# One routed-expert and gated-feed-forward layer on one core: register loads, two-part q copies and the second layer norm moved between engines

## The chip, the core and the metric

The kernel runs on one core of one Trainium2 chip. The metric is the device time of one launch in microseconds; the median of three runs is taken. The core has five instruction queues that run side by side and wait for each other by semaphores: the matrix engine (PE), the vector engine (DVE), the scalar engine (ACT), GpSimd (POOL) and the queue that starts transfers (SP).

## The reference

There are 1024 tokens of width 256 (x), one token id each, and four experts whose gate, up and down weights are all the same 256 x 256 matrix `ctx[e]`. The expert of a token is its id divided by 3125, at most 3.

```python
h  = layernorm(x)
y  = (silu(h @ ctx[e].T) * (h @ ctx[e].T)) @ ctx[e].T      # e = expert of the token
x1 = x + y
h2 = layernorm(x1)
def bit_linear(a, w, b):
    scale = 127 / max(|a|, per token)                       # activations rounded to 8 bits
    a_dq  = round(a * scale) / scale
    gamma = mean(|w|);  w_dq = clip(round(w / gamma), -1, 1) * gamma   # weights -1, 0, 1
    return a_dq @ w_dq.T + b
out = x1 + bit_linear(silu(bit_linear(h2, gate_w, gate_b)) * bit_linear(h2, val_w, val_b), out_w, out_b)
```

The feed-forward part widens 256 to 1024 (gate and value) and comes back to 256.

## The kernel before

The tokens are sorted by expert on the chip, and handled in that order in eight tiles of 128, in four pairs. A counting sort on DVE and PE gives `token_at`; POOL gathers the eight tiles of x by it (`gather(t)`, line 322) and scatters the eight result tiles at the end (line 329). Most tiles belong to one expert. PE reads the expert of each tile (line 1006) and the three tiles that hold a border between experts (line 1012) into registers, since these numbers pick the weights. Between the register loads `warm` issues dummy products (line 855) whose result nobody reads.

**First part, the expert layer.** For each pair b: DVE takes statistics of two tiles (`stats1`, line 667), POOL raises variance to the power -1/2 (`make_rstd`, line 336), DVE normalises the even tile (`norm1_even`, lines 677 and 680) and ACT the odd one (`norm1_odd`, line 464); PE transposes both (`transpose_h`, line 865), ACT copies them out of PSUM (`copy_ht`, line 430), PE multiplies by the expert's weights (`product`, line 877), ACT takes silu (line 440), DVE multiplies by the product itself (`make_gu`, line 685), PE transposes (`transpose_g`), ACT copies, PE projects (`project`, line 909 or 915), and DVE adds to x (`add_y`, line 747, or 753 at borders). There are two further entries for the tiles that hold a border. `ADDED` and `X1_READY` count these additions.

**The weights of the feed-forward part** are reduced to -1, 0, 1 meanwhile, in pieces: ACT sums absolute values (`sum_weights`, line 452), PE sums over partitions (`total_weights`, line 925), DVE makes gamma (`make_gamma`), ACT finds the sides (`find_side`, line 458), and DVE writes a quarter of a matrix (`quantise(i, c)`, line 582).

**Second part, per pair.** DVE takes statistics again (`stats2_`), POOL makes `rstd2`, DVE and ACT normalise, DVE finds the largest absolute value and from it the scale (`find_scale`, lines 699 to 705), ACT rounds (`round_h2`, line 475), and POOL writes the scale in three bfloat16 parts with other numbers into a matrix `coef` (`coefficients`, lines 371 to 383). PE transposes the rounded values and `coef` (`transpose_q`, lines 936 and 939; the second result is called ct), and ACT copies both out (`copy_qt`, lines 480 and 482).

**Third part, per tile j.** Two halves c of gate and value products (`gate_value(j, c)`, line 955, and the bias as one more product with `coef_t`, line 959); ACT takes silu (line 530), DVE multiplies (`make_hid`, line 788), finds the largest value (line 798) and the scale, POOL rounds (line 411), PE transposes (`transpose_hidden`, line 968), ACT copies to `hid_t` (line 537), PE makes the output product (`output`, line 979), and DVE finishes the tile (`finish`, line 794).

Nothing reorders instructions: every engine runs its own list in the order in which it is written, and the order of these lists is what the change edits. A PE loop over j issues `gate_value(j + 2, 0)`, `transpose_hidden(j)`, `gate_value(j + 2, 1)`, `output(j)`.

## Time and profile before

| | us |
|---|---|
| runs | 99.62, 97.49, 99.49 (median 99.49) |
| time of the profiled execution | 97.09 |
| its span on the core | 95.3 |
| busy: PE, DVE, ACT, POOL | 70.7, 68.9, 53.2, 45.1 |

The time of an execution holds 1.8 us beside the span. Busy times are averages over stages: the engines take turns in being the one that is waited for. The page's line of the granted clock has one digit per 2.4 us of the span, 9 for the full one.

### The profile page before, as it was taken

What the parts mean: (1) busy time and instruction counts of PE and PEld (TensorE: products, weight loads), DVE (VectorE), ACT (ScalarE), POOL (GpSimd) and SP (SyncE); (2) the same over time, 40 slices, a digit from 0 to 9 for tenths busy, and PEclk for the clock granted to TensorE, in tenths of its full rate; (3) what the DMA queues carried; (4) which work ended last, traced back from release to release, by engine and by line L of the source; (5) the groups of instructions that cost most, each with busy time, mean ns of one, the idle gap of its engine ahead of it and who ended that gap; (6) DMA issues with size and microseconds to landing.
All of it is one profiled execution on the core that took longest, in us unless ns stands there. A gap on an engine that the chain in (4) does not pass through costs nothing.

```text
span 95.3 us, 1425 instructions
## 1 busy us (share of the span) xinstructions
PE 70.7 (74%) x406; PEld 43.8 (46%) x410; DVE 68.9 (72%) x199; ACT 53.2 (56%) x82; POOL 45.1 (47%) x86
## 2 busy tenths in 40 slices
PE   0124778696989999995429880999999999994710
PEld 0112124483869998884212320525555454553600
DVE  0384795554485948887499999999667999799620
ACT  5044982445769559026464546359959547295500
POOL 7006778382020040020773766088846587762470
PEclk9999999999999999999996699759999999999999
DMA  2799499368600001000000000000010101011031
GB/s 49 199 392 363 107 194 387 77 83 275 249 7 0 0 0 7 3 0 0 0 3 3 0 7 0 0 0 0 3 55 0 60 2 55 0 55 55 0 110 55
DMA packets 3599, 6.81 MB, mean 71 GB/s; under 512 B 1672, under 2 KB 2056, under 8 KB 3592
## 3 DMA queue, kind: packets, MB, share of 16 engines
q1 hardware_dynamic: 2680, 4.53, 16.1%
q0 software_dynamic: 768, 2.10, 6.8%
q10 hardware_dynamic: 144, 0.10, 0.4%
q8 instruction: 3, 0.05, 0.2%
q14 instruction: 4, 0.03, 0.1%
HBM read 5.65 MB, written 1.05 MB: 70 GB/s over the span
## 4 chain that ended last, share of the span: by engine, by line
PE 45%; DVE 22%; issue 14%; ACT 9%; POOL 2%; DMA 2%; POOLq 1%; SPq 0%; DVEq 0%; ACTq 0%
PE bank L877 8%; PE bank L955 7%; PE bank L979 7%; PE bank L855 6%; PE bank L909 4%; ACT hid_t L537 4%; DVE hid L788 3%; PE bank L885 3%; PE bank L959 3%; DVE hid_max L798 3%; DVE x_sb L747 2%; DMA consts_sb<-table 2%; PE bank L865 2%; DVE stats L667 2%; PE bank L968 2%
## 5 line engine op out<-in xcount | busy, mean ns | idle before, releaser
L955 PE MATMUL bank<-w_q,qt 128*128 128x512 bf16 x60 | 17.3, 413 | 4.4 <-DVE hid L788 2.9
L530 ACT ACTIVATE gate_act<-bank,deq 128x512 f32<-128x512 f32 x16 | 11.0, 688 | 12.6 <-PE bank L959 11.3
L336 POOL TENSOR_TENSOR rstd<-var_eps,minus_half 128x2 f32<-128x2 f32 x8 | 6.0, 749 | 19.4 <-DVE var_eps L673 19.3
L788 DVE SCALAR_TENSOR_TENSOR hid<-bank,deq,gate_act 128x512 f32<-128x512 f32 x16 | 11.7, 745 | 2.5 <-ACT gate_act L530 2.5
L411 POOL TENSOR_SCALAR hid<-hid,scale_h 128x1024 f32<-128x1024 f32 x7 | 8.0, 1149 | 9.2 <-DVE scale_h L803 9.2
L322 POOL DMA_INDIRECT x_sb<-x,token_at x8 | 8.1, 1018 | 7.0 <-DVE token_at L624 5.1
L877 PE MATMUL bank<-ctx_sb,ht 128*128 x32 | 9.6, 451 | 1.7 <-ACT ht L430 1.7
L955 PEld LDWEIGHTS bank<-w_q,qt 128*128 128x128 bf16 x64 | 5.8, 103 | 9.8 <-DVE hid L788 3.4
L329 POOL DMA_INDIRECT out<-result,token_at x8 | 8.0, 999 | 4.3 <-DVE result L794 3.5
L798 DVE TENSOR_REDUCE hid_max<-hid 128x1 f32<-128x1024 f32 (+1 forms) x8 | 9.2, 1153 | 0.3
L582 DVE SCALAR_TENSOR_TENSOR w_q<-w_sb,neg_half,side 128x512 bf16<-128x512 f32 x12 | 8.6, 745 | 0.4 <-ACT side L458 0.4
L909 PE MATMUL bank<-ctx_sb,gt 128*128 x32 | 7.8, 387 | 1.3 <-ACT gt L446 1.3
L979 PE MATMUL bank<-w_q,hid_t 128*128 128x256 bf16 x56 | 7.4, 276 | 1.8 <-ACT hid_t L537 1.3
L877 PEld LDWEIGHTS bank<-ctx_sb,ht 128*128 128x128 f32 x32 | 6.9, 225 | 3.5 <-issue 2.4
L537 ACT ACTIVATE hid_t<-bank,unlift 128x1024 bf16<-128x1024 f16 x7 | 7.8, 1108 | 1.2 <-PE bank L968 1.2
L452 ACT ACTIVATE w_abs<-w_sb 128x1024 bf16<-128x1024 f32 x6 | 6.3, 1050 | 3.7 <-DMA w_sb<-gate_t 3.6
L458 ACT ACTIVATE side<-w_sb,half 128x1024 bf16<-128x1024 f32 x6 | 6.7, 1142 | 2.0 <-DVE inv_gamma L577 2.0
L667 DVE BATCH_NORM_STATS2 stats<-x_sb 128x6 f32<-128x256 f32 x16 | 6.1, 415 | 2.3 <-DMA x_sb<-x,token_at 2.3
L440 ACT ACTIVATE gu<-bank 128x512 f32<-128x512 f32 (+1 forms) x6 | 3.4, 561 | 7.3 <-PE bank L877 5.5
L855 PE MATMUL bank<-pairs_sb 128*128 128x384 f16 x13 | 6.3, 498 | 1.5 <-issue 1.4
L464 ACT ACTIVATE h<-x_sb,shift,rstd 128x256 f32<-128x256 f32 x8 | 4.6, 593 | 4.7 <-DVE shift L677 4.7
L979 PEld LDWEIGHTS bank<-w_q,hid_t 128*128 128x128 bf16 x56 | 5.0, 98 | 4.2 <-issue 3.0
(116 smaller groups left out, 132.1 us busy)
## 6 DMA issues: line engine op xcount, KB each, us to landing
w_sb<-gate_t SPq DMA_DIRECT2D x2, 512.0 KB, 4.6
w_sb<-val_t SPq DMA_DIRECT2D x2, 512.0 KB, 6.1
ctx_sb<-ctx_t SPq DMA_DIRECT2D x2, 512.0 KB, 5.1
w_sb<-out_t SPq DMA_DIRECT2D x2, 512.0 KB, 5.8
eyes_sb<-eyes SPq DMA_DIRECT2D x1, 128.0 KB, 4.9
x_sb<-x,token_at POOLq DMA_INDIRECT x8, 5.1
out_b_sb<-out_b SPq DMA_DIRECT2D x1, 128.0 KB, 4.1
out<-result,token_at POOLq DMA_INDIRECT x8, 2.6
```

Of the source, the lines that this page charges most:

```text
L322: pool.indirect_dma_start(out=x_sb[:, t, :], out_offset=None, in_=x[:, :], in_offset=bass.IndirectOffsetOnAxis(ap=token_at[:, t:t + 1], ax ...
L530: act.activation(gate_act[:, j % 2, c * 512:(c + 1) * 512], gv_ps[2 * c], ACT.Silu, scale=deq[:, j, 0:1]).then_inc(gate_made, 1)
L537: act.activation(hid_t[:, m % 2, :, :], hidt_ps[m % 2], ACT.Identity, bias=unlift[:, :]).then_inc(hidt_made, 1)
L582: dve.scalar_tensor_tensor(w_q[:, i, part], w_sb[:, i, part], neg_half[:, i:i + 1], side[:, i, part], ALU.is_lt, ALU.min).then_inc(w_q_mad ...
L667: dve.bn_stats(st[:, t, :], x_sb[:, t, :]).then_inc(chain, 1)
L788: dve.scalar_tensor_tensor(hid[:, j % 2, part], gv_ps[2 * c + 1], deq[:, j, 1:2], gate_act[:, j % 2, part], ALU.mult, ALU.mult).then_inc(h ...
L798: dve.tensor_reduce(to, hid[:, j % 2, part], AXIS_X, ALU.max, apply_absolute_value=True).then_inc(done, 1)
L855: pe.matmul(p_ps[0][:, 0:3 * P], ones16, pairs_sb[:, :], start=True, stop=True)
L877: last = pe.matmul(p_ps[n % 2][:, j * F:(j + 1) * F], ht[:, k, t, :], ctx_sb[:, expert[t], k, :], start=(k == 0), stop=(k == KD - 1))
L909: last = pe.matmul(y_ps[m % 2][:, s, :], gt[:, of % 2, (fb * 2 + s) * P:(fb * 2 + s + 1) * P], ctx_sb[:, expert[2 * of + s], fb, :], start ...
L955: pe.matmul(gv_ps[2 * c + i], qt[:, j, k, :], gate_val[i][:, k, c * 512:(c + 1) * 512], start=(k == 0), stop=False)
L979: last = pe.matmul(o_ps(j), hid_t[:, j % 2, k, :], w_out[:, k, :], start=(k == 0), stop=(k == KH - 1))
```

## The change

It edits the order of the lists, and some of what they hold.

- PE: the first `total_weights` goes behind two register loads; the last border's register is loaded after the first transposes; two dummies go behind `total_weights(1)`, one behind `transpose_h(0)` and two behind `transpose_h(1)`, the last three into another bank.
- SP: the first half of ctx is sent for at `token_made` and no longer when the first gathered tile is there. POOL: gather 4 goes behind the first `rstd`.
- DVE: a new order of `quantise`, `stats1` and `make_gu`; for the last two pairs the statistics of the second layer norm go behind the first and second tile's scales, and their `norm2_even` goes to ACT (`norm2_both`) and the shifts to POOL (`make_shift2`).
- POOL: `coefficients(0)` goes ahead of `make_rstd2(1)`; those of pairs 2 and 3 come one tile apart.
- `transpose_q` signals its two results apart (`qt_done`, `ct_done`), `ct_ps` lies in bank 0, and `copy_qt` and `gate_value` wait for each by itself. `transpose_q(2)` and `transpose_q(3)` go behind `output(1)` and `output(3)`. Output products use one bank until tile 5 (before: until tile 3).

```diff
@@ sync
-            sp.wait_ge(x_in[0], 16)
             for i in range(2):
+                sp.wait_ge((token_made, x_in[0])[i], (1, 16)[i])
                 sp.dma_start(ctx_sb[:, 2 * i:2 * i + 2, :, :], ctx_t[:, 2 * i:2 * i + 2, :, :]).then_inc(ctx_in[i], 16)
@@ gpsimd
+            def make_shift2(b):
+                pool.wait_ge(rstd2_made, b + 1)
+                for t in range(2 * b, 2 * b + 2):
+                    last = pool.tensor_scalar(shift2[:, t:t + 1], mean_var2[:, t, 0:1], rstd2[:, t:t + 1], -1.0,
+                                              ALU.mult, ALU.mult)
+                last.then_inc(shift2_made, 1)
...
             make_rstd2(0)
-            make_rstd2(1)
             pool.wait_ge(gamma_made, 6)
             pool.wait_ge(made, 10)
             coefficients(0)
+            make_rstd2(1)
             coefficients(1)
-            make_rstd2(2)
-            make_rstd2(3)
...
+                if j == 0:
+                    make_rstd2(2)
+                    make_shift2(2)
                 if j == 1:
                     coefficients(2)
+                    make_rstd2(3)
+                    make_shift2(3)
+                if j == 2:
                     coefficients(3)
@@ scalar
+            def norm2_both(b):
+                norm(2 * b, rstd2, shift2, shift2_made, h2_even_made)
+                norm2_odd(b)
...
                                        bias=unlift[:, :]).then_inc(hidt_made, 1)
-                        if j in (3, 4):
-                            copy_qt(j - 1)
                 if j == 0:
                     copy_qt(1)
                 if j == 1:
-                    norm2_odd(2)
-                    norm2_odd(3)
+                    norm2_both(2)
                 if j == 2:
-                    for t in range(4, TILES):
-                        round_h2(t)
+                    round_h2(4)
+                    round_h2(5)
+                    norm2_both(3)
+                if j == 3:
+                    copy_qt(2)
+                    round_h2(6)
+                    round_h2(7)
+                if j == 5:
+                    copy_qt(3)
@@ vector
-            stats1(2)
             make_gu(0)
-            norm1_even(2)
-            quantise(1, 0)
+            stats1(2)
+            quantise(1, 1)
+            norm1_even(2)
+            quantise(1, 2)
+            make_gu(1)
             stats1(3)
-            make_gu(1)
+            quantise(1, 3)
             norm1_even(3)
-            quantise(1, 1)
...
+            quantise(2, 0)
             add_y(1)
-            quantise(2, 0)
             quantise(2, 1)
+            quantise(2, 2)
             add_y(2)
@@ tensor
                 output(j)
+                if j in (1, 3):
+                    transpose_q((j + 3) // 2)
```

Three places of the lists are spoken of below. **DVE, between the last `make_gu` of the expert layer's first five entries (line 685, 256 wide) and the border additions.** Before:

```order
L685 TENSOR_TENSOR gu<-gu,bank 128x256 [waits silu_made]
L747 SCALAR_TENSOR_TENSOR x_sb<-bank,mask,x_sb 128x256 [waits y_done]
L747 SCALAR_TENSOR_TENSOR x_sb<-bank,mask,x_sb 128x256
L582 SCALAR_TENSOR_TENSOR w_q<-w_sb,neg_half,side 128x512 [waits side_made] x2
L753 ISA [waits y_added,y_done]
```

and now:

```order
L708 TENSOR_TENSOR gu<-gu,bank 128x256 [waits silu_made]
L605 SCALAR_TENSOR_TENSOR w_q<-w_sb,neg_half,side 128x512 [waits side_made]
L772 SCALAR_TENSOR_TENSOR x_sb<-bank,mask,x_sb 128x256 [waits y_done]
L772 SCALAR_TENSOR_TENSOR x_sb<-bank,mask,x_sb 128x256
L605 SCALAR_TENSOR_TENSOR w_q<-w_sb,neg_half,side 128x512 [waits side_made] x2
L778 ISA [waits y_added,y_done]
```

One more quarter of the output weights is written ahead of the border additions, and it stands ahead of `add_y(1)`.

**DVE, from the scale of the second pair to the first tile's `make_hid`** (names: h is the normalised input, `scale_x` its scale, hid the hidden values). Before:

```order
L705 RECIPROCAL scale_x<-step_x 128x2 [waits scale_chain]
L747 SCALAR_TENSOR_TENSOR x_sb<-bank,mask,x_sb 128x256 [waits y_added,y_done]
L747 SCALAR_TENSOR_TENSOR x_sb<-bank,mask,x_sb 128x256
L582 SCALAR_TENSOR_TENSOR w_q<-w_sb,neg_half,side 128x512 [waits side_made] x2
L747 SCALAR_TENSOR_TENSOR x_sb<-bank,mask,x_sb 128x256 [waits y_added,y_done]
L747 SCALAR_TENSOR_TENSOR x_sb<-bank,mask,x_sb 128x256
L667 BN_STATS stats<-x_sb 128x6 [waits y_added] x2
L670 BN_AGGR mean_var<-stats 128x2 [waits ln2_chain] x2
L673 TENSOR_SCALAR var_eps<-mean_var 128x2 [waits ln2_chain]
L667 BN_STATS stats<-x_sb 128x6 [waits y_added] x2
L670 BN_AGGR mean_var<-stats 128x2 [waits ln2_chain] x2
L673 TENSOR_SCALAR var_eps<-mean_var 128x2 [waits ln2_chain]
L788 SCALAR_TENSOR_TENSOR hid<-bank,deq,gate_act 128x512 [waits gate_made] x2
```

and now:

```order
L728 RECIPROCAL scale_x<-step_x 128x2 [waits scale_chain]
L772 SCALAR_TENSOR_TENSOR x_sb<-bank,mask,x_sb 128x256 [waits y_added,y_done]
L772 SCALAR_TENSOR_TENSOR x_sb<-bank,mask,x_sb 128x256
L605 SCALAR_TENSOR_TENSOR w_q<-w_sb,neg_half,side 128x512 [waits side_made]
L809 SCALAR_TENSOR_TENSOR hid<-bank,deq,gate_act 128x512 [waits gate_made] x2
```

Two additions (one `add_y`), one quarter of weights and the statistics of two pairs have left this place.

**PE, from the output product of tile 3 to the first half of tile 6.** Before, q of the last pair (`transpose_q(3)`) came in the pass j = 2, so nothing stood here:

```order
L979 MATMUL bank<-w_q,hid_t 128x256 [waits hidt_made,result_made]
L979 MATMUL bank<-w_q,hid_t 128x256 x7
L955 MATMUL bank<-w_q,qt 128x512 [waits qt_made,hid_made]
L955 MATMUL bank<-w_q,qt 128x512 x3
```

and now:

```order
L1006 MATMUL bank<-w_q,hid_t 128x256 [waits hidt_made,result_made]
L1006 MATMUL bank<-w_q,hid_t 128x256 x7
L959 MATMUL bank<-eyes_sb,h 128x128 [waits h2_rounded,ct_made,qt_made]
L959 MATMUL bank<-eyes_sb,h 128x128 x3
L964 MATMUL bank<-eyes_sb,coef 128x128 [waits coef_made]
L964 MATMUL bank<-eyes_sb,coef 128x128
L979 MATMUL bank<-w_q,qt 128x512 [waits qt_made,hid_made]
L979 MATMUL bank<-w_q,qt 128x512 x3
```

The transposes stand directly ahead of the product that reads their copy. Between output product 1 and tile 4 it is the same.

## Rows read from the trace of the kernel before

**Rows 1.** The page: the granted clock in 40 slices.
```profile
PEclk9999999999999999999996699759999999999999
```

**Rows 2.** Windows of PE: stretch in us, its length, busy (instructions), granted clock.
```profile
18.00:22.00 4.00, 3.62 (x9) 1.00 0.54 90
...
46.00:48.00 2.00, 0.29 (x5) 1.00 0.00 0
48.00:50.00 2.00, 0.56 (x4) 1.00 0.02 4
...
52.00:54.00 2.00, 2.00 (x10) 0.50 0.01 4
...
57.00:60.00 3.00, 0.46 (x3) 1.00 0.00 0
...
62.00:64.00 2.00, 2.00 (x6) 0.50 0.00 0
```

**Rows 3.** Chain of work that ended last, early part: start, length, what.
```profile
18.38 3.78 PE bank L877 x8
...
23.78 2.00 PE bank L877 x8
```

**Rows 4.** Timeline, start of the expert layer: start, length, engine, line, what.
```profile
10.66 0.50 PE L855 MATMUL bank<-pairs_sb 128*128 128x384 f16 x1 [0.17 <-issue]
...
11.75 1.41 DVE L582 SCALAR_TENSOR_TENSOR w_q<-w_sb,neg_half,side 128x512 bf16<-128x512 f32 x2
```

**Rows 5.** The gathers of x, line 322: duration min/median/max in ns, first and last start; landing.
```profile
L322 POOL DMA_INDIRECT x_sb<-x,token_at x8: 946/984/1192, 7.6 to 20.4; - x8
...
DMA to landing us min/median/max: 3.1/5.1/6.9
```

**Rows 6.** Timeline, statistics of the last pair to its transposes.
```profile
25.99 0.76 DVE L667 BATCH_NORM_STATS2 stats<-x_sb 128x6 f32<-128x256 f32 x2 [1.42 <-DMA x_sb<-x,token_at]
...
27.07 0.68 DVE L685 TENSOR_TENSOR gu<-gu,bank 128x512 f32<-128x512 f32 x1
...
28.16 0.60 ACT L464 ACTIVATE h<-x_sb,shift,rstd 128x256 f32<-128x256 f32 x1 [0.78 <-DVE shift L677]
...
29.21 0.60 PE L865 MATMUL bank<-eyes_sb,h 128*128 128x128 f32 x4
```

**Rows 7.** Timeline, additions of the expert layer and second layer norm.
```profile
36.65 0.88 DVE L747 SCALAR_TENSOR_TENSOR x_sb<-bank,mask,x_sb 128x256 f32<-128x256 f32 x2 [0.38 <-PE bank L909]
...
44.48 0.17 DVE L705 RECIPROCAL scale_x<-step_x 128x2 f32<-128x2 f32 x1
...
45.79 0.69 POOL L336 TENSOR_TENSOR rstd<-var_eps,minus_half 128x2 f32<-128x2 f32 x1 [3.17 <-DVE var_eps L673]
...
46.43 0.22 POOL L371 CAST coef<-scale_x 128x24 bf16<-128x24 f32 x1
...
46.71 0.60 ACT L464 ACTIVATE h<-x_sb,shift,rstd 128x256 f32<-128x256 f32 x1 [0.94 <-DVE shift L677]
...
47.81 0.22 POOL L383 CAST coef<-scale_r 128x8 bf16<-128x8 f32 x1
...
48.41 0.69 ACT L480 ACTIVATE qt<-bank,unlift 128x512 bf16<-128x512 f16 x1 [1.10 <-PE bank L939]
```

**Rows 8.** Timeline, first tile of the feed-forward part.
```profile
49.73 0.81 PE L955 MATMUL bank<-w_q,qt 128*128 128x512 bf16 x3 [1.36 <-ACT coef_t L482]
...
50.84 1.89 PE L955 MATMUL bank<-w_q,qt 128*128 128x512 bf16 x4
...
54.91 1.22 DVE L798 TENSOR_REDUCE hid_max<-hid 128x1 f32<-128x1024 f32 x1
```

**Rows 9.** Timeline, PE from the transposes of the last q to tile 6.
```profile
71.09 0.39 PE L936 MATMUL bank<-eyes_sb,h 128*128 128x128 f16 x4
...
72.75 1.05 PE L979 MATMUL bank<-w_q,hid_t 128*128 128x256 bf16 x8
...
77.73 1.03 PE L955 MATMUL bank<-w_q,qt 128*128 128x512 bf16 x4
```

More of the change, by code:

```diff
@@ L385, in _ @@
             pool.wait_ge(token_made, 1)
-            for t in range(5):
+            for t in range(4):
                 gather(t)
@@ L389, in _ @@
             make_rstd(0, var_eps, rstd, var_ready, rstd_made)
+            gather(4)
             gather(5)
@@ L467, in norm1_odd @@
             def norm1_odd(b):
-                norm_odd(b, rstd, shift, shift_made, h_odd_made)
+                norm(2 * b + 1, rstd, shift, shift_made, h_odd_made)
             def norm2_odd(b):
-                norm_odd(b, rstd2, shift2, shift2_made, h2_odd_made)
+                norm(2 * b + 1, rstd2, shift2, shift2_made, h2_odd_made)
+            def norm2_both(b):
+                norm(2 * b, rstd2, shift2, shift2_made, h2_even_made)
+                norm2_odd(b)
             def round_h2(t):
@@ L480, in copy_qt @@
                 act.activation(qt[:, pair(b), :, :].rearrange("p j k t -> p (j k t)"),
[L481 to L482 removed]
+                               qt_ps.rearrange("p j k t -> p (j k t)"), ACT.Identity,
+                               bias=unlift[:, :]).then_inc(qt_made, 1)
+                act.wait_ge(ct_done, b + 1)
+                act.activation(flat(coef_t[:, pair(b), :]), flat(ct_ps), ACT.Copy).then_inc(ct_made, 1)
             sum_weights(0, 0)
@@ L756, in _ @@
             add_y(0)
-            quantise(1, 2)
-            quantise(1, 3)
             make_gu(2)
@@ L773, in _ @@
             stats2_(1)
+            add_y(4)
             norm2_even(1)
             find_scale(1)
-            add_y(4)
-            quantise(2, 2)
+            add_y(5)
             quantise(2, 3)
-            add_y(5)
-            stats2_(2)
-            stats2_(3)
             def make_hid(j, c):
@@ L851, in _, with warm @@
         def _(pe):
-            def warm(count):
+            def warm(count, i=0):
                 for _ in range(count):
-                    pe.matmul(p_ps[0][:, 0:3 * P], ones16, pairs_sb[:, :], start=True, stop=True)
+                    pe.matmul(p_ps[i][:, 0:3 * P], ones16, pairs_sb[:, :], start=True, stop=True)
             def transpose_h(b):
@@ L999, in _, with load_expert, load_edge @@
             pe.wait_ge(made, 6)
-            total_weights(0)
             pe.wait_ge(expert_made, 2)
             expert = []
+            edge = []
+            def load_expert(t):
+                expert.append(pe.value_load(expert_of[0:1, t:t + 1], min_val=0, max_val=E - 1))
+            def load_edge(i):
+                edge.append(pe.value_load(edge_tile[0:1, i:i + 1], min_val=0, max_val=TILES - 1))
             for t in range(TILES):
                 warm(1)
-                expert.append(pe.value_load(expert_of[0:1, t:t + 1], min_val=0, max_val=E - 1))
-            warm(1)
-            total_weights(1)
-            edge = []
-            for i in range(E - 1):
-                warm(1)
-                edge.append(pe.value_load(edge_tile[0:1, i:i + 1], min_val=0, max_val=TILES - 1))
-            warm(1)
+                load_expert(t)
+                if t == 1:
+                    total_weights(0)
+            for i in range(2):
+                warm(1)
+                load_edge(i)
+            total_weights(1)
+            warm(2)
             pe.wait_ge(eyes_in, 16)
             transpose_h(0)
+            warm(1, 1)
+            load_edge(2)
             pe.wait_ge(ctx_in[0], 16)
```

44 lines of the change are left out of this document (24 added, 20 removed).

## The prediction

> **What bounds the kernel now.** I read the page first, then the windows of PE with the granted clock, then the chain that ended last, then the timeline of each engine around the places that the change edits. Its busy times stand in the table above: PE 70.7 us and DVE 68.9 us, near three quarters of the span both, so neither is the bound throughout; the question is who is waited for in which stretch. Three stretches matter.
>
> (a) Up to about 31 us the expert layer waits for its own input chain: gathers, statistics, powers on POOL. PE's products run slow at first: eight of them take 3.78 us, eight of the same form later 2.00 us [rows 3]. That ratio is 1.2 against 2.4 GHz. The column of the granted clock reads 1.00 there [rows 2], so for the start the pace of the rows is the evidence, not the column. The rise came between these two groups, after PE had run the first group and the transposes behind it without a pause.
>
> (b) From 31 to 43 us PE is full, and the critical piece leads from `add_y(1)` over the border additions into the second layer norm [rows 7]. Then PE starves: it is busy 0.29 us of 2 from 46 to 48 us and 0.56 of 2 from 48 to 50, and the clock that follows is half, 0.50 in 52 to 54 us; it starves again, 0.46 of 3 us from 57 to 60, and is at 0.50 in 62 to 64 [rows 2]; the page's line has 66 and 75 there and 9 everywhere else [rows 1]. In both holes DVE is the one that is waited for: it does additions, weights, statistics and norms while the first tile's products lie ready.
>
> (c) From 65 us on PE runs without gaps, some 4.1 us per tile: output(2) begins at 72.75 and the first half of tile 6 at 77.73, which is a full pass (4.1) and an output product (0.88) [rows 9].
>
> **The change part by part.** I carry the difference "after minus before" from landmark to landmark; a bold number is the difference reached there, a bold number called a step is one term.
>
> *Start.* The register loads with their dummies go at one per 0.50 + 0.17 = 0.67 us [rows 4]; two of them now stand ahead of `total_weights(0)`, which so comes some 0.8 later (two loads, 1.3, less some 0.5 that it used to wait for its own input). The first quantise follows it 0.8 later; one quantise (1.41 / 2 = 0.70 [rows 4]) has left the way of the first statistics. Net +0.1 for h of pair 0. On the other side one register load fewer stands ahead of the first transposes, which began after the last dummy; they are now held by h alone, end 0.3 earlier, and the load that was put behind them (0.67) fits beside the copy of their result. First product at about 18.05 instead of 18.38 [rows 3]. The dummies fill pauses of 0.9 and 0.8 us around it; if the clock rises one group earlier, half of the first group is worth up to 0.9 us. But this gain has nobody to use it: the last pair's statistics began at 25.99, waiting for their gather, and its h was ready at 28.76, with transposes at 29.21 [rows 6]. Now they stand behind `make_gu(1)` (0.68 [rows 6]), which begins at 25.6 with an early clock and 26.3 with a late one; so the statistics begin at 26.3 to 27.0, and the transposes at 29.1 to 29.7. Bounds -0.1 and +0.5, I take the middle, **+0.2**. Gather 4 comes 3 us later; its statistics have been moved behind `make_gu(0)`, so they cover it. Its cover gone, it would cost what it is late, under 1 us.
>
> *The quarter of weights ahead of add_y(1).* Its input comes from ACT only just before `add_y(1)` began, at 36.65 after 0.38 us of idling [rows 7]; 0.70 us of DVE work goes in front, and two quarters still follow before the border additions. Bounds 0.70 less that idle time, 0.32, and 0.70; I take a step of +0.55, since most of the idle time is over when the input comes. The second layer norm is at **+0.75**.
>
> *Coefficients before the second rstd, and q apart.* The seven steps of `coefficients(0)` took from 46.43 to 48.03 because they stood behind the rstd of pair 1 (45.79), though scale_x was ready at 44.65 [rows 7]. Now they run at 45.4 to 47.0, and the rstd at 47.1 to 47.8, that is 1.3 later. The copy of q used to wait for ct, 48.41 [rows 7]; it no longer does, but on ACT it stands behind the normalised odd tile of pair 1 (0.60), which waits for that rstd: 47.95 to 48.55, then the copy (0.69), 49.3. First gate product at 49.4 against 49.73 [rows 8], **-0.3**: most of what the signals release, the later rstd takes back.
>
> *DVE freed.* Before the first `make_hid` DVE now has one `add_y` and one quarter (0.88 + 0.70) behind scale_x(1); the other addition and the quarter lie earlier in pauses, and two pairs' statistics later. It is free at 51.2; silu of the first half comes at about 51.0 to 51.7, so now PE and ACT are waited for. The largest value of tile 0, at 54.91 before [rows 8], begins at 53.4 if the clock stays high: **-1.5**. Then one set of statistics (about 1.15) follows tile 0 and one tile 1, and POOL gets two shifts per pair. The hole of 57 to 60 us closes to pauses of about 1 us, and so does the second stretch at half clock. Of the 2.5 idle us in the hole [rows 2] pauses of 1.3 us are left, so another 1.2 is won: **-2.7** when tile 3 starts, the high point.
>
> *What takes it back.* ACT now normalises both tiles of pair 3 (2 x 0.60 less overlap, 1.1) ahead of tile 3's silu, and waits for rstd and shift of that pair, whose statistics come behind `find_scale(2)`: PE idles 1.0 us at output(1). `transpose_q(2)` stands directly ahead of the product that needs it: six transposes (0.39 for four [rows 9]), the copy (0.69 [rows 7]) and two waits of 0.05 stop PE for 0.75 us. The roundings on ACT cost another 0.2. At output(2), 72.75 before [rows 9], the difference is about **-0.9**. `transpose_q(3)` does the same behind output(3), and there PE is the bound: transposes 0.45 and copy and waits 0.75, a step of +1.2. At tile 6, 77.73 before [rows 9], I get **+0.3**, and from there both kernels have the same list. With a clock that stays high this is 97.09 + 0.3 = 97.4.
>
> *The clock near 50 us.* Between 46 and 50 us PE was idle for 3.15 us of 4 [rows 2]; now one pause of 2.0 us is left ahead of the first gate product (47.4 to 49.4). Nothing shows that a pause of this size leaves the clock up. It fell after that stretch and after 57 to 60 us, and nowhere in the last 30 us, where pauses stay under 1 us [rows 1, 2]. Floor of the price: 0. Ceiling: one gate half at half pace, 1.89 against 1.03 for four products [rows 8, 9], with its bias 1.05. I take the ceiling, since the new pause is nearer to the rows that fell. **97.09 + 0.3 + 1.0 = 98.4 us.**
>
> The profiled execution (97.09) is close to the fastest run shown, 97.49; the median, 99.49, is another level, 2 us up, and the trace does not show what it holds. The likely cause is a longer stretch at half clock in the holes of (b), which the change narrows. So I expect the new kernel's runs nearer to each other, and 98.4 to be 1.1% under the median shown.
>
> A rule against the early transfer. The gathers took 3.1 us to land at best, 5.1 in the median [rows 5]; the 3.1 is the quiet time that the change now fills with half of ctx. The Trainium skill (DMA: Bandwidth & Descriptors, Arbitration) says that each DMA engine goes round robin between its queues by packet; by that the first tiles would lose a few tenths, within the slack of the sum. The trace speaks for more: the rival below.
>
> **The rivals.**
>
> *The clock stays high at 50 us.* For it: the pause is shorter by a third, and coming products are denser. Against: see above. 97.4.
>
> *A long stretch at half clock (slower than before).* If the clock falls so late that tile 0's second half runs out under it, PE then waits for silu and the q copy (about 0.8 us) and may miss its rise. Tile 1's two halves run at half pace as well, 2 x 1.05 more: 98.4 + 2.1 = 100.5. It decides if the pause for q of pair 1, near 53 us, is over about 1 us. Before, PE was busy in all of 52 to 54 us and the clock came back [rows 1, 2].
>
> *The early transfer delays the gathers.* If tiles 0 and 1 take the median 5.1 us instead of about 3.1 [rows 5], tile 1, issued some 1.4 us behind the first at 7.6 [rows 5], lands at 14.1, and the first statistics wait 0.9 us beyond 13.2, when DVE is there (11.75 and 1.41 [rows 4]). Less the slack, all moves by about 0.8: 99.2. For it: the transfer has the larger packets in the same engines. Against: half of ctx is then out of the way of gathers 2 and 3.
>
> **How the numbers follow.** Forecast 0.40; clock high 0.30; gathers late 0.12; long half clock 0.10; the rest, 0.08, is what I mis-sized: the two stalls by q could be hidden in part (-1), or the last pair's gather later still (+1). The range for 8 in 10 reaches from 0.8 under the high-clock case to just under the long half clock: 96.6 to 100.2. Two per cent, about what a measurement of this kernel can tell, is 97.5 and 101.5 here. Under 97.5 lies nearly all of the high-clock case: 0.30. Above 101.5 only a sum of mishaps: 0.07. Between: 0.63.
>
> **What would show it.** In the new profile: first product at 18.0 with the last pair's transposes no earlier than 29.1; second layer norm's first statistics 0.7 later than 40.6; q copied before ct, first gate product near 49.4; granted clock below 1 once near 50 and not near 61; PE without a hole at 57 to 60; gaps of about 1.2 us on PE behind output(1) and output(3). I am wrong if these gaps are hidden, if the clock never falls, or if the first statistics wait for their gather.

## The result: slower by about 1.4 to 2.4%

Four runs of the changed kernel took 102.56, 99.51, 99.54 and 100.57 us (median 100.06) beside a median of 98.63 of the kernel before: ratio 1.0241 with an interval of 1.0134 to 1.0348. Run again among the experiments it took 100.52 (100.04 to 100.64) beside 98.44 in 19 runs of the kernel before: 1.0143 (1.0048 to 1.0237). Both intervals lie above 1, so it is slower. The ratios with intervals, here and below, compare executions in the faster of two states of the device only, and so are not the quotients of the medians (1.0145 and 1.0211 here). The forecast was 98.4 us, with most weight on no change that could be told (0.63); the two medians lie just under and just over the top of its range, 100.2.

The busy times hardly tell it. The page of the changed kernel, in the profiled execution of 102.56 us (span 100.7):

```profile
PE 75.3 (75%) x412; PEld 44.3 (44%) x412; DVE 67.4 (67%) x195; ACT 54.5 (54%) x84; POOL 46.3 (46%) x90
...
PEclk9999999999999999999975998599859999999997
```

DVE has 1.5 us less to do and PE 4.6 more. Nearly all of that is half clock, of which this line shows three stretches, where [rows 1] had two. That is not a property of the change. The same program again has one (with PE busy 71.4 us), and its page reads:

```profile
PEclk9999999999999999999996699999999999999996
```

So I compare landmarks, and take this second execution (100.64 us, span 98.8) where the clock matters. Starts in us:

| landmark | before | changed, second execution | difference | forecast of it |
|---|---|---|---|---|
| first product | 18.38 | 18.36 | 0.0 | -0.3 |
| first product for a border tile (behind all four pairs) | 31.38 | 33.19 | +1.8 | +0.2 |
| statistics of the second layer norm | 40.61 | 43.33 | +2.7 | +0.75 |
| first gate product | 49.73 | 51.29 | +1.6 | -0.3 |
| largest value of tile 0 | 54.91 | 56.48 | +1.6 | -1.5, -0.5 with the clock's fall |
| output(2) | 72.75 | 75.03 | +2.3 | -0.9, +0.1 with it |
| largest value of tile 6 | 82.36 | 85.88 | +3.5 | +0.3, +1.3 with it |

The largest losses are +1.8 ahead of 33 us, which was forecast at +0.2, and +1.2 between output(2) and tile 6, which was forecast at +1.2. Smaller ones lie ahead of the second layer norm (+0.9) and of output(2) (+0.7), and 1.2 is won ahead of the first gate product.

**Where the first 1.8 us went.** The timeline of the changed kernel (first profiled execution), DVE and POOL from 23 to 30 us; start, length, engine, line, what, and in brackets the idle time ahead and what ended it:

```profile
23.33 0.75 DVE L690 BATCH_NORM_STATS2 stats<-x_sb 128x6 f32<-128x256 f32 x2
...
24.41 0.74 DVE L605 SCALAR_TENSOR_TENSOR w_q<-w_sb,neg_half,side 128x512 bf16<-128x512 f32 x1
25.77 0.16 DVE L700 SCALAR_TENSOR_TENSOR shift<-mean_var,rstd 128x2 f32<-128x2 f32 x1 [0.62 <-POOL rstd L338]
...
26.17 0.75 DVE L605 SCALAR_TENSOR_TENSOR w_q<-w_sb,neg_half,side 128x512 bf16<-128x512 f32 x1
27.08 0.69 DVE L708 TENSOR_TENSOR gu<-gu,bank 128x512 f32<-128x512 f32 x1 [0.17 <-ACT gu L454]
27.69 0.74 DVE L690 BATCH_NORM_STATS2 stats<-x_sb 128x6 f32<-128x256 f32 x2
```

```profile
24.59 1.15 POOL L338 TENSOR_TENSOR rstd<-var_eps,minus_half 128x2 f32<-128x2 f32 x1 [3.19 <-DVE var_eps L696]
28.94 1.12 POOL L338 TENSOR_TENSOR rstd<-var_eps,minus_half 128x2 f32<-128x2 f32 x1 [3.21 <-DVE var_eps L696]
```

DVE runs one chain: statistics of pair 2, a quarter of weights, a wait for rstd, the norm, a quarter, `make_gu(1)`, and only then the statistics of the last pair, at 27.69 where they began at 25.99 [rows 6]. A quarter is a quarter of a weight matrix, written by `quantise`. And the rstd that it waits for is itself longer: 1.15 and 1.12 us, each time beside a quarter (24.41 above, 28.76 for the second), against 0.68 to 0.72 for the same instruction in the kernel before. PE feels it as a wait for DVE ahead of the last pair's transposes, which stood at 29.21 [rows 6]:

```profile
30.72 0.66 PE L887 MATMUL bank<-eyes_sb,h 128*128 128x128 f32 x4 [0.70 <-DVE h L703]
```

### The profile page after: what moved, and what is told of

The parts are those of the page before. It is cut to its first block, busy times and chain, and to the rows that moved or that the text cites. A ratio compares the mean times of both kernels' runs of the same rounds, so it can differ in the third digit from the quotient of the medians.

```text
span 100.7 us, 1436 instructions
## 1 busy us (share of the span) xinstructions
PE 75.3 (75%) x412; PEld 44.3 (44%) x412; DVE 67.4 (67%) x195; ACT 54.5 (54%) x84; POOL 46.3 (46%) x90
## 3 DMA queue, kind: packets, MB, share of 16 engines
HBM read 5.65 MB, written 1.05 MB: 66 GB/s over the span
## 4 chain that ended last, share of the span: by engine, by line
PE 37%; DVE 28%; ACT 12%; issue 9%; POOL 7%; DMA 2%; POOLq 1%; DVEq 1%; SPq 0%; ACTq 0%
PE bank L979 9%; PE bank L1006 6%; PE bank L899 6%; POOL rstd L338 5%; ACT hid_t L556 4%; DVE stats L690 4%; DVE hid_max L819 4%; PE bank L907 3%; DVE hid L809 3%; PE bank L986 3%; DVE w_q L605 2%; DVE h_max L722 2%; ACT qt L497 2%; DMA consts_sb<-table 2%; PE bank L931 2%
## 5 line engine op out<-in xcount | busy, mean ns | idle before, releaser
L979 PE MATMUL bank<-w_q,qt 128*128 128x512 bf16 x64 | 19.5, 433 | 5.5 <-ACT qt L497 3.4
L338 POOL TENSOR_TENSOR rstd<-var_eps,minus_half 128x2 f32<-128x2 f32 x8 | 7.0, 871 | 16.7 <-DVE var_eps L696 16.5
L477 ACT ACTIVATE h<-x_sb,shift,rstd 128x256 f32<-128x256 f32 x10 | 5.8, 597 | 10.7 <-DVE shift L700 7.9
L877 PE MATMUL bank<-pairs_sb 128*128 128x384 f16 x15 | 6.9, 504 | 2.2 <-issue 1.3
L931 PEld LDWEIGHTS bank<-ctx_sb,gt 128*128 128x128 f32 x32 | 5.8, 190 | 2.6 <-issue 1.2
```

The source lines that it names most:

```text
L338: pool.tensor_tensor(to[:, pair(b)], variance[:, pair(b)], minus_half[:, :], ALU.pow).then_inc(done, 1)
L931: last = pe.matmul(y_ps[m % 2][:, s, :], gt[:, of % 2, (fb * 2 + s) * P:(fb * 2 + s + 1) * P], ctx_sb[:, expert[2 * of + s], fb, :], start ...
L979: pe.matmul(gv_ps[2 * c + i], qt[:, j, k, :], gate_val[i][:, k, c * 512:(c + 1) * 512], start=(k == 0), stop=False)
```

## Experiments

Twelve runs, the kernel before beside each group. All edits are to the changed kernel unless another is named.

### The changed kernel unchanged

> The changed kernel once more, unchanged, to see it against the kernel before on one chip and to get a second trace of it. Both theories: 1.5 to 3% slower than before. Landmarks (start in us) as in its first trace: product of the border tiles (L907) at 33.1, first statistics of the second layer norm at 43.3, first gate product at 51.2, output product of tile 2 at 77.0. If the clock dips near 51, 62 and 72 us of the first trace are a matter of that one execution, they lie elsewhere and the landmarks after 51 move by up to 2 us.

100.52 us, 1.0143 (1.0048 to 1.0237). Its landmarks are the table above. In the start its four transposes at 21.93 took 0.61 us, so the clock had risen by then, where the first profiled execution shows 1.06 at 21.85; the border product came at 33.19 and 33.14. An earlier rise gives this kernel nothing: DVE is waited for.

One difference between executions matters for the landmarks of the start. DVE's first instruction waits for a table of constants to land, and that is not always at the same time (the kernel before, this execution, and that of the next experiment):

```profile
3.51 0.18 DVE L590 TENSOR_TENSOR at_least<-ids_sb,consts_sb 128x24 f16<-128x24 int32 x1 [3.51 <-DMA consts_sb<-table]
```

```profile
3.17 0.18 DVE L613 TENSOR_TENSOR at_least<-ids_sb,consts_sb 128x24 f16<-128x24 int32 x1 [3.17 <-DMA consts_sb<-table]
```

```profile
3.67 0.18 DVE L613 TENSOR_TENSOR at_least<-ids_sb,consts_sb 128x24 f16<-128x24 int32 x1 [3.67 <-DMA consts_sb<-table]
```

In every kernel with the changed start of PE `total_weights(0)` begins 6.12 to 6.14 us behind this instruction, so what follows moves with it. In the others the instruction began at 3.07 to 3.25, so against the second execution only the next experiment has to be corrected by more than 0.1 us. In the kernel before `total_weights(0)` waits for ACT's sum instead, which ended at 8.30, so its late table does not move it.

### DVE's order of the first part as before

```diff
-            quantise(0, 1) / stats1(0) / quantise(0, 2) / norm1_even(0) / make_gamma(1) / stats1(1) ...
+            quantise(0, 1) / quantise(0, 2) / stats1(0) / quantise(0, 3) / norm1_even(0) / stats1(1) ...
             add_y(0)
+            quantise(1, 2)
+            quantise(1, 3)
```

> The changed kernel with DVE's order of the first layer norm, make_gu and quantise as in the kernel before (statistics of pairs 2 and 3 ahead of make_gu 0 and 1; quarters 1,2 and 1,3 of the weights behind add_y 0). Theory 'order' (the statistics behind make_gu cost the 1.8 us that the border product has lost): the border product returns from 33.1 to 31.4 +-0.3 and the total falls by 1.3 to 1.8 us. Rival 'early transfer or late gather' (the transfer of ctx or gather 4 costs it): it stays at 32.5 or later.

99.13 us, 1.0102 (1.0050 to 1.0154), 1.4 less. But the border product comes at 32.84, only 0.35 earlier. Of that 0.5 is the later table of this execution: reckoned from DVE's first instruction it is 0.85 earlier (29.17 against 30.02). A quarter stands ahead of the first statistics again while gamma still comes late, so the first product began at 19.53, by the same reckoning 0.67 later. From the first product to the border product it is 13.31 us, against 14.83 in the changed kernel and 13.00 before: so the order accounts for the longer way, and the later start that is left hides half of the gain. This experiment alone does not bring the landmark back to the 31.4 that was expected; DVE's and PE's old lists together do (31.41, below). Most of the rest is the clock, which in this execution fell in another place:

```profile
PEclk9999999999999999999999997599999999999999
```

Here the largest value of tile 0 comes 4.18 us behind the first gate product and no longer 5.19, and the way from there to tile 6, in which the fall lies, takes 29.41 us, as long as without any fall (29.40 in the next experiment). So this fall cost nothing.

### The two rstd not beside a quarter

```diff
-            quantise(1, 1)
             norm1_even(2)
+            quantise(1, 1)
...
-            quantise(1, 3)
             norm1_even(3)
+            quantise(1, 3)
```

> The changed kernel with two quarters of weights moved behind the even norm of the same pair, so that no quantise runs on DVE beside POOL's power of pairs 2 and 3 in the first layer norm. Theory 'collision' (POOL's power takes 1.15 and 1.12 us instead of 0.7 there because a DVE instruction with two operands in SBUF runs beside it): the two powers take 0.68 to 0.75, the border product comes 0.5 to 0.9 us earlier than in the unchanged one. Rival 'POOL is slow after a long idle time': they stay at 1.1.

The same two instructions in its timeline:

```profile
24.64 0.72 POOL L338 TENSOR_TENSOR rstd<-var_eps,minus_half 128x2 f32<-128x2 f32 x1 [3.20 <-DVE var_eps L696]
28.96 0.68 POOL L338 TENSOR_TENSOR rstd<-var_eps,minus_half 128x2 f32<-128x2 f32 x1 [3.61 <-DVE var_eps L696]
```

With nothing moved but the two quarters they take 0.72 and 0.68, and the border product comes 0.46 earlier (32.73; the forecast was 0.5 to 0.9). So the neighbour costs 0.43 and 0.44 us. They still come after 3.20 and 3.61 us of idling, so the rival, a POOL that is slow after a long idle time, is out. The last pair's statistics begin no earlier (27.71), so only the second one reaches the end of the part. It is not just any neighbour: in the kernel before the rstd at 27.25 took 0.68 beside the `make_gu` at 27.07 [rows 6], one of whose inputs lies in a PSUM bank. The Trainium skill (SBUF — State Buffer, Who interferes with whom) says that a DVE operation with two inputs in SBUF contends with a GpSimd one that reads SBUF, over a pair of ports that only one of them holds at a time. The quarter reads `w_sb` and `side`, and the measured 0.43 us agrees: the quarter that began at 24.41 ended 0.56 us after the rstd began. The time as a whole is no witness: 101.45 us in four runs from 99.16 to 102.37, 1.0253 (1.0115 to 1.0391), while the profiled one, 99.16, shows full clock up to the end of the work:

```profile
PEclk9999999999999999999999999999999999999995
```

In this execution the first gate product comes at 50.84 and the largest value of tile 0 at 55.02, 4.18 us on; in the second execution above it is 5.19, and in the first 5.73, each with one fall of the clock between. That fall costs 1.0 to 1.5 us. In the first execution the way from tile 0 to tile 6 is 30.85 us against 29.40: two more falls cost 1.45 together.

### The quarters of matrix 2 behind the additions again

```diff
-            quantise(2, 0)
             add_y(1)
+            quantise(2, 0)
             quantise(2, 1)
-            quantise(2, 2)
             add_y(2)
...
             add_y(5)
+            quantise(2, 2)
             quantise(2, 3)
```

> The changed kernel with one quarter of the output weights taken from ahead of add_y 1 and put behind add_y 5, as many as before stand between. The prediction's step: the second layer norm's first statistics come 0.5 to 0.7 us earlier (42.6 to 42.8 instead of 43.3); the quarter costs 0.7 later only if DVE is waited for ahead of the first make_hid, which the trace denies (idle 0.75 before it). Total: 0.5 to 0.7 us less. Rival: the gain is lost again behind the rstd of pair 1, total unchanged.

99.39 us, 1.0089 (1.0052 to 1.0125). The statistics of the second layer norm begin at 42.68 and not at 43.33. Of these 0.65 us 0.06 stood already at the border product; from there it is 9.55 us and not 10.14: 0.59, where the forecast's step was 0.55.

### Transposes of q, copies and signals as before

```diff
                 transpose_hidden(j)
+                if j in (1, 2):
+                    transpose_q(1 + j)
                 if j + 2 < TILES:
                     gate_value(j + 2, 1)
                 output(j)
-                if j in (1, 3):
-                    transpose_q((j + 3) // 2)
```

Also the single signal, ct in bank 7, the copies of q beside `hid_t`, and two output banks from tile 3.

> The changed kernel with the q transposes of pairs 2 and 3 where the kernel before has them (behind the hidden transposes of tiles 1 and 2), their copies behind those of hid_t, both results in one bank under one signal, and output products in two banks from tile 3. Theory 'stall' (the transposes directly ahead of the product that reads them stop PE twice for about 1.2 us, and PE is the bound there): from tile 0's largest value to tile 6's (29.4 us in a trace of the changed order without a dip of the clock) it takes 1.8 to 2.6 us less, and the total is 1.8 to 2.6 us less. Rival 'ACT takes it back' (the copies delay silu of tile 4 as before): under 1 us less.

98.42 us, 1.0006 (0.9962 to 1.0051): with this part taken back the changed kernel's whole distance to the one before is gone. What it costs is seen in the second execution of the changed kernel, at the last pair's q:

```profile
80.00 0.39 PE L959 MATMUL bank<-eyes_sb,h 128*128 128x128 f16 x4
...
80.22 0.28 PE L964 MATMUL bank<-eyes_sb,coef 128*128 128x128 bf16 x2
...
80.42 0.69 ACT L497 ACTIVATE qt<-bank,unlift 128x512 bf16<-128x512 f16 x1 [0.71 <-PE bank L959]
...
81.25 1.02 PE L979 MATMUL bank<-w_q,qt 128*128 128x512 bf16 x4 [0.76 <-ACT qt L497]
```

The transposes are followed at once by the products that need them, and PE stands for the copy. Put back, the transposes and the copy run while PE has a gate half and an output product to do:

```profile
72.33 0.39 PE L956 MATMUL bank<-eyes_sb,h 128*128 128x128 f16 x4
72.56 0.28 PE L959 MATMUL bank<-eyes_sb,coef 128*128 128x128 bf16 x2
...
72.88 0.81 PE L974 MATMUL bank<-w_q,qt 128*128 128x512 bf16 x3
73.56 0.69 ACT L497 ACTIVATE qt<-bank,unlift 128x512 bf16<-128x512 f16 x1
...
73.95 1.05 PE L1000 MATMUL bank<-w_q,hid_t 128*128 128x256 bf16 x8
74.83 1.03 PE L974 MATMUL bank<-w_q,qt 128*128 128x512 bf16 x4
```

From the largest value of tile 0 to that of tile 6 it is 29.40 us with the change and 27.03 without: 2.4 us for the two places. The output banks were put back in the same edit and were not tried by themselves. The first gate product, on the other hand, comes 8.44 us behind the second layer norm's statistics and not 7.96, which is what the separate signals are worth: 0.48, or 0.26 by the next experiment's 8.18, which has them too.

### Without the added dummies

```diff
-            warm(2)
...
-            warm(1, 1)
...
-            warm(2, 1)
```

> The changed kernel without the five dummy products in the pauses (two behind the second total, one behind the first and two behind the second transposes). If the dummies bring PE's clock up earlier, the rise to full pace (22.0 to 24.5 us in four traces) comes later than 24.5, the second group of expert products takes over 3 us instead of 2.0 to 2.4, and the total is 0.5 to 1 us more. The prediction's view (nobody can use an early rise, the first layer norm holds): product of the border tiles within 0.3 us of 33.1, and total unchanged.

100.25 us, 1.0214 (1.0136 to 1.0293), and the changed kernel in the other group 1.0143 (1.0048 to 1.0237): no difference that can be told. The four transposes at 21.86 took 0.60, the high pace, so without these dummies the clock rose as early as in the earliest execution with them. The border product came at 33.09. The dummies neither help nor cost anything that can be measured.

### Three parts put back together

```diff
 DVE's order of the first part, the quarters of matrix 2, and all of q as in the three experiments above
```

> The changed kernel with three parts taken back at once: DVE's order of the first layer norm, the quarter of weights ahead of add_y 1, and the q transposes. If the three steps add up (1.4, 0.5 and about 2.2 us), it runs at 95.5 to 96.5 us, 2 to 3% faster than the kernel before, since what is left (statistics of the second layer norm moved out of the way of the first tile, coefficients ahead of the second rstd) is a gain of 1.5 to 2.7 us in the prediction. If what is left gains nothing, it runs as the kernel before (97.5 to 99.5).

96.90 us, 0.9819 (0.9719 to 0.9919): faster than the kernel before. What is left of the change is a gain, and the three parts together hid it. The three gains were expected to add up to 95.5 to 96.5 us.

### The same, and the first tile finished ahead of a scale

```diff
-                if j == 2:
-                    find_scale(3)
                 if j >= 2:
                     dve.wait_ge(deq_out_made, j - 1)
                     finish(j - 2)
+                if j == 2:
+                    find_scale(3)
```

> As the one before, and the result of tile 0 is finished ahead of the scale of the last pair on DVE, since output product 1 waits for it (bank shared): output product 1 waited 1.07 us for that in the first trace of the changed kernel. Theory: PE is the bound from there, so 0.5 to 1 us less. Rival: the last pair's scale comes 0.5 us later, and its q copy holds PE at tile 6 or the gain is hidden: within 0.2 us.

95.78 us, 0.977 (0.9682 to 0.9859). The intervals of this kernel and the one before overlap, so the part's worth is read from the landmark: tile 0 to tile 6 takes 26.82 us and not 27.15, 0.33 less. In the changed kernel PE waited 1.07 us for `finish(0)` ahead of output(1), since the change had put a scale before it and both outputs share a bank; with three parts put back it waited 0.84 for it, and here the wait is for ACT and 0.48 (second execution of the changed kernel, then this kernel):

```profile
69.66 1.05 PE L1006 MATMUL bank<-w_q,hid_t 128*128 128x256 bf16 x8 [1.07 <-DVE result L815]
```

```profile
66.72 1.03 PE L1000 MATMUL bank<-w_q,hid_t 128*128 128x256 bf16 x8 [0.48 <-ACT hid_t L555]
```

The last four experiments take this kernel apart; they ran in one group, with 97.51 us for the kernel before.

### In it, PE's start as before

```diff
+            total_weights(0)
             for t in range(TILES):
                 warm(1)
                 expert.append(...)
-                if t == 1:
-                    total_weights(0)
...
-            warm(1, 1)
-            load_edge(2)
```

> The kernel with three parts put back and finish(0) ahead of find_scale(3), and in it TensorE's start as before: total_weights(0) ahead of all register loads, every register load and every dummy ahead of the first transposes, none between. Theory A (the late total_weights(0) holds the first gamma, the first quantise and with it the first statistics): total_weights(0) begins some 1.3 us earlier, the first product at 18.4 us instead of 19.1, the border products 0.3 to 0.6 us earlier, the span 0.3 to 0.6 shorter: about 95.3 us. Rival B (the last pair's gather and the work on vector and POOL set the border products whatever the start): first product earlier, border products within 0.2 us, time the same. Rival C (the load that then stands ahead of the first transposes takes the gain back): first product no earlier than 18.9.

95.53 us (94.53 to 97.96), 0.9778 (0.9719 to 0.9836). The landmarks are Theory A's: `total_weights(0)` at 8.42 instead of 9.39, the first statistics at 13.09 instead of 14.07, first product 18.41 instead of 19.11, border product 31.41 instead of 32.14, which is the place of the kernel before, 31.38. The place of the clock's fall differs: here it lies at 49 to 54 us, and tile 0's largest value comes 5.16 us behind the first gate product, against 3.97 with the fall at 58 to 62. So the spans (93.8 and 93.5) don't show the 0.7. Time and ratio are the same as without this edit, within the intervals. With DVE's old order the later `total_weights(0)` costs 0.7 us at the landmark (0.6 by DVE's first instruction, at 3.10 and 3.25); with the new order this is covered, because a quarter has left the way of the first statistics.

### In it, ctx and gather 4 as before

```diff
-            for i in range(2):
-                sp.wait_ge((token_made, x_in[0])[i], (1, 16)[i])
+            sp.wait_ge(x_in[0], 16)
+            for i in range(2):
...
-            for t in range(4):
+            for t in range(5):
```

> The kernel with three parts put back and finish(0) ahead of find_scale(3), and in it both halves of ctx sent after the first gather has landed, and gather 4 in its old place ahead of the first rstd. Theory A (the early half of ctx costs the gathers nothing that anyone waits for): the first statistics begin within 0.2 us of their place, time the same within 0.3 us. Rival B (the early half delays the first gathers): the gathers of tiles 0 and 1 land up to 1 us earlier and the border products come 0.3 to 0.8 us earlier. Rival C (the early half is a gain, as the expert products no longer wait for it): first product later by over 0.2 us.

96.05 us, 0.9866 (0.9823 to 0.9910), against 0.9778 just above and 0.9770 in the other group; intervals meet. The border product is at 31.95 and 32.14, and 28.88 and 28.89 us behind DVE's first instruction, so it has not moved. The gathers' landing times are 3.2, 4.3 and 6.1 us (least, median, most), and with the early half of ctx 3.0, 4.2 and 5.2. So no gather lands later with the early half, and the forecast's rival of delayed gathers is out; in the changed kernel too they took 3.0, 3.9 and 5.1. The edit moves the half and gather 4 together, so what each does alone is not shown. Whether the early half is worth half a microsecond the runs leave open.

### In it, the coefficients behind the second rstd again

```diff
+            make_rstd2(1)
...
             coefficients(0)
-            make_rstd2(1)
             coefficients(1)
```

> The kernel with three parts put back and finish(0) ahead of find_scale(3), and in it the rstd of pair 1 again ahead of coefficients(0), as in the kernel before. The q copy goes by the single signal that q and its coefficients share here. Theory A (the coefficients hold the first q copy): first gate product 0.8 to 1.3 us later, time 0.5 to 1.3 us longer. Rival B (what the coefficients gain, the later rstd takes back, as forecast): first gate product within 0.3 us, time within 0.3 us.

97.15 us, 0.9952 (0.9911 to 0.9992): 0.9 to 1.9% slower than the three kernels with the coefficients first (0.9866, 0.9778, 0.977). The first gate product comes 8.90 us behind the statistics of the second layer norm, and 8.23 to 8.45 with the coefficients first, so the order itself is worth 0.45 to 0.65. More came with the clock, of which the page shows two falls here where the others have one. The first lies ahead of tile 0's largest value, 5.73 us behind the first gate product and 3.97 to 5.16 in the others. The second, near 60 us, cost nothing: tile 0 to tile 6 takes 26.82 us, as in the others. Whether two are the rule for this order I can't say from one trace.

### In it, the second layer norm of pairs 2 and 3 as before

```diff
+            make_rstd2(2)
+            make_rstd2(3)
...
-                    norm2_both(2)
+                    norm2_odd(2)
+                    norm2_odd(3)
...
+            stats2_(2)
+            stats2_(3)
             def make_hid(j, c):
```

> The kernel with three parts put back and finish(0) ahead of find_scale(3), and in it the second layer norm of pairs 2 and 3 as before: both sets of statistics on vector ahead of the first tile's hidden product, the even tiles normalised on vector, rstd ahead of the tiles on POOL, both additions in their old places. Theory A (this part is what frees vector and is the change's real gain): largest value of tile 0 about 1.5 us later against the first gate product, border product to output(2) 1.5 to 2 us longer, time 97.3 to 97.8 us. Rival B (the work is only moved onto ACT, whose late silu takes it back): time within 0.4 us of the kernel that it is made from.

98.27 us, 1.0101 (1.0061 to 1.0142): 2.7 us more than the 95.53 of the start experiment in the same group, and 1.0101 against the 0.977 of the kernel that it is made from (another group). The edit also takes the additions, scales and roundings of these pairs back to their old places. This part is the change's gain. DVE does two additions, a quarter pair and two sets of statistics ahead of the first tile, and the products wait for it; the first gate product, in this kernel's timeline:

```profile
50.80 1.04 PE L968 MATMUL bank<-w_q,qt 128*128 128x512 bf16 x4 [3.19 <-DVE x_sb L761]
```

After that the clock stays low for about twice as long as in the one fall of the changed kernel's second execution (0.67, 0.50 and 0.98 in the windows from 52 to 58), in windows of PE (stretch, its length, busy and count, granted clock, DMA):

```profile
52.00:54.00 2.00, 2.00 (x8) 0.59 0.01 4
54.00:56.00 2.00, 1.33 (x9) 0.50 0.00 0
56.00:58.00 2.00, 2.00 (x6) 0.50 0.04 8
58.00:60.00 2.00, 1.96 (x8) 0.71 0.00 0
```

That is the long stretch at 1.2 GHz which the forecast's second rival described, with its pause in the middle (0.67 us of the 2 us from 54 to 56), but it came where this part is taken out; the two executions of the changed kernel show shorter ones.

## Why the forecast was wrong, step by step

- **Start, +0.2: the step that failed.** Measured +1.8 at the border product. The chain up to the first statistics was right: `total_weights(0)` 0.8 later, first statistics 13.25 against 13.08 (forecast +0.1). The last pair's was not. I had its statistics at 26.3 to 27.0 and its transposes at 29.1 to 29.7; they were at 27.69 and 30.72. I took `make_gu(1)` as ready when ACT was, at 25.6 or 26.3, and did not lay DVE's own list end to end: rstd wait, norm and a quarter, which alone end at 26.9. And I priced rstd by the rows in which no quarter stood beside it, though the kernel before had one with 1.09 us beside the quarter at 14.15. In the changed kernel neither the lower pace at the start nor a gather was waited for there. The 1.6 us beyond the forecast are 1.0 by the later statistics (27.69 against the middle, 26.65), 0.3 on the way to the transposes (3.03 against 2.75), where the second rstd's 0.44 lies, and 0.25 from there to the border product (2.42 against 2.17 before). With DVE's and PE's old lists the landmark is back at 31.41. DVE's list alone gave back 0.85 by DVE's first instruction, since the later start of PE, covered in the changed kernel, then costs 0.7; the 0.2 that is left is tied to no part.
- **The first product, -0.3.** It did not move in the span's time (18.38, 18.36), and nobody could have used it, as said.
- **Early clock, no gain: right.** 33.19 with the early rise, 33.14 with the late one. In the kernels with the old order it does matter: 31.53 where four transposes at 22.38 took 0.60, and 32.14 where at 22.68 they took 1.06.
- **The quarter ahead of `add_y(1)`, +0.55.** 0.59 by its experiment. The whole way from border product to second norm grew by 0.9, 10.14 against 9.23; without the quarter it is 9.55, so 0.3 of it is not tied to a part.
- **Coefficients first and q apart, a step of -1.05.** 7.96 us against 9.12 from the statistics to the first gate product: -1.16. By experiment 0.45 to 0.65 for the one and 0.26 to 0.48 for the other. The forecast's reading (b), that DVE is waited for in both holes, does not hold for the first: there PE waited for POOL's coefficients (1.79 us, ahead of 48.09) and then for ACT's copy of them (1.36, [rows 8]), as its own term for this part says.
- **DVE freed, a step of -1.2, and the clock, +1.0.** At full clock 4.18 us against 5.18, -1.0; with the fall 5.19, 0.0 where -0.2 was forecast. One fall near 50 us cost the 1.0 that was taken, or 1.5 in the first execution. How often it falls I had not asked: 0 to 3 times in executions of nearly one program. From tile 0's largest value to tile 3's first product (65.25 before, 65.49 now) another 1.33 was won, forecast 1.2. The sign given for it failed even so: PE still stood for 1.61 us ahead of 60.02, waiting for DVE. The expectation that the new kernel's runs would lie nearer to each other failed in the first group (99.51 to 102.56, against 97.49 to 99.62) and held in the second (100.04 to 100.64, against 97.51 to 99.81).
- **What takes it back, a step of +0.6 up to output(2).** 18.55 us against 17.84: +0.7. The size is right in part by luck. The forecast has PE idle 1.0 us at output(1), because ACT normalises pair 3 and waits for its rstd; PE stood there for 1.07 us, but for `finish(0)` on DVE, which the forecast does not name. With that out of the way the wait for ACT is 0.48. The terms named from tile 3 on (1.0, 0.75 and 0.2) also add up to 1.95, which makes -0.75 of the -2.7 and not -0.9; measured are 2.04.
- **q of the last pair, a step of +1.2.** From output(2) to tile 6's largest value 10.85 against 9.61: +1.24.

Measured in the second execution +3.55 (100.64 against 97.09; +3.52 at tile 6), forecast +1.3, and the missing 2.25 is 1.6 in the start, 0.35 up to the second norm, and 0.3 in the others. In medians it is less, 2.1 us of 98.44, since the 97.09 from which the sum was made lies at the lower end of the kernel before, whose medians in four groups were 97.51 to 98.63. What sets these levels stays open. The forecast's guess, a longer half clock, finds no support: of the 19 executions in one group eight took 99.37 to 99.81 us with a mean granted clock of 0.956 to 0.957, and eleven took 97.51 to 98.52 with 0.947 to 0.965.

The chances gave +1 us one line, "the last pair's gather later still", and nothing to DVE's order. A rival with the right mechanism was missing: that the statistics of the last pair wait behind everything that DVE had been given ahead of them.

## What to carry to other kernels

When an engine's list is written in a new order, lay it end to end with each wait before trusting a landmark: the head of the next batch (here statistics) belongs ahead of fillers and of products that are not yet asked for. A transpose and its copy go a product or two ahead of their reader; two such places directly before it cost 2.4 us. Before two executions are compared by a landmark, look at where each of them began its first dependent instruction, and where its clock fell. And a change of many parts should be split before it is judged: the whole was 1.4 to 2.4% slower, and with three parts put back and one order mended it is 2.3% faster than the kernel before (0.977).

## What the runs showed of the hardware

- A power of 128x2 numbers on POOL takes 0.68 to 0.72 us alone and 1.08 to 1.15 where a quarter on DVE with two operands in SBUF had begun up to 0.25 us before it. Each time the lengthening was what was left of the quarter less about 0.13 us: 0.43 of 0.56, 0.44 of 0.56, and 0.06 of 0.19 where the quarter was nearly over (17.60 and 18.15 in the changed kernel, 0.78 us). POOL's cast of `coef` does the same: 0.22 us, and 0.67 where it began at 52.58 beside the quarter at 52.43, in the changed kernel's timeline:

```profile
52.43 0.74 DVE L605 SCALAR_TENSOR_TENSOR w_q<-w_sb,neg_half,side 128x512 bf16<-128x512 f32 x1
...
52.58 0.67 POOL L387 CAST coef<-scale_r 128x16 bf16<-128x16 f32 x1
```

- The granted clock fell to half 0, 1 or 3 times in executions whose instruction lists are the same or nearly so. What a fall cost depended on its place: 1.0 and 1.5 us ahead of tile 0's largest value (5.19 and 5.73 us against 4.18), and nothing at 58 to 62 us (29.41 us against 29.40), where PE waits for DVE between the tiles anyway.
- The first register load on PE and its dummy took 0.92 us (7.52 to 8.44), the later ones 0.66.
